# Group statistics and row constants of an attention block: each small float32 product of TensorE replaced by one float32r product over split columns

## The edit

The three products take a float32r matrix (`same_group_r`, `ones_r`) and four columns instead of two: the rounded parts of both images' columns, then the remainders. Each is one float32r product in place of a float32 one. VectorE splits the channels' means behind `bn_aggr` and the spreads behind `spread` (a copy and a subtraction each); GpSimd splits `const_terms` and copies the two matrices once. VectorE adds the halves when it reads a result: one half goes through `half_sum`, then an addition gives the value. In the mean, `dev` now waits for that sum.

```diff
@@ -202,6 +202,12 @@
         m_hi, m_lo = ([sb(f"{name}{i}", [P, P], F32R) for i in range(1 + PAIR)] for name in ("m_hi", "m_lo"))
         bk_rows = sb("bk_rows", [P, P])
         ones = sb("ones", [P, P])
+        ones_r, same_group_r = (sb(name, [P, P], F32R) for name in ("ones_r", "same_group_r"))
+        mean_parts, spread_parts, const_parts = (sb(name, [P, 2, PAIR], F32R) for name in ("mean_parts", "spread_parts",
+                                                                                         "const_parts"))
+        half_sum = sb("half_sum", [P, PAIR])
         u0 = sb("u0", [P, P + 1])
         fb0 = sb("fb0", [P, 1])
         wv_n = sb("wv_n", [P, PAIR, V_STEP])
...
@@ -443,7 +455,7 @@
             for c in range(CHUNKS):
                 nc.gpsimd.tensor_copy(dots[c][:, :, P], u0[:, P:P + 1].broadcast_to([P, PER])).then_inc(const_ready, 1)
                 row_products(0, c)
-            nc.gpsimd.memset(ones[:], 1.0).then_inc(ones_ready, 1)
+            nc.gpsimd.memset(ones[:], 1.0).then_inc(ones_step, 1)
             nc.gpsimd.memset(same_group[:], 1.0 / GSIZE).then_inc(consts_step, 1)
             pool.wait_ge(consts_step, 2)
             view = same_group[:].rearrange("p (g e) -> p g e", e=GSIZE)
@@ -453,7 +465,7 @@
             pool.wait_ge(consts_step, 3)
             nc.gpsimd.affine_select(out=view, in_=view, compare_op=ALU.is_ge, fill=0.0, base=GSIZE - 1,
                                     pattern=[[GSIZE, GROUPS], [0, GSIZE]], channel_multiplier=-1
-                                    ).then_inc(group_ready, 1)
+                                    ).then_inc(consts_step, 1)
 
             for c in range(CHUNKS):
                 cols = slice(c * COLS, (c + 1) * COLS)
@@ -469,10 +481,23 @@
             for n in range(SLOTS):
                 if n in dots_at:
                     row_products(*dots_at[n])
+                if n == TILES:
+                    pool.wait_ge(consts_step, 4)
+                    nc.gpsimd.tensor_copy(same_group_r[:], same_group[:]).then_inc(group_ready, 1)
+                    pool.wait_ge(ones_step, 1)
+                    nc.gpsimd.tensor_copy(ones_r[:], ones[:]).then_inc(ones_ready, 1)
                 if n in terms_at:
                     pair = terms_at[n]
                     pool.wait_ge(products_ready, pair + 1)
                     nc.gpsimd.tensor_tensor(const_terms[:], biases_qk[:].broadcast_to([P, PAIR]), products[:],
+                                            ALU.subtract).then_inc(const_step, 1)
+                    if pair:
+                        pool.wait_ge(*freed(("bias2", pair - 1, 0)))
+                    pool.wait_ge(const_step, 2 * pair + 1)
+                    nc.gpsimd.tensor_copy(const_parts[:, 0, :], const_terms[:]).then_inc(const_step, 1)
+                    pool.wait_ge(const_step, 2 * pair + 2)
+                    nc.gpsimd.tensor_tensor(const_parts[:, 1, :], const_terms[:], const_parts[:, 0, :].bitcast(F32),
                                             ALU.subtract).then_inc(bias_ready, 1)
                     nc.gpsimd.tensor_tensor(fb[:], nf[:], gn_a[:], ALU.mult).then_inc(bias_a_ready, 1)
                 if n in refine_at:
@@ -697,21 +722,30 @@
                                             ).then_inc(freed(use)[0], 1)
                 elif kind == "mean":
                     dve.wait_ge(aux_ready, u + 1)
-                    nc.vector.tensor_copy(gmean[:], row[:, :PAIR]).then_inc(gn_step, 1)
-                    nc.vector.tensor_tensor(dev[:], mv[s][:, :, 0], row[:, :PAIR], ALU.subtract
-                                            ).then_inc(freed(use)[0], 1)
+                    nc.vector.tensor_copy(half_sum[:], row[:, PAIR:2 * PAIR]).then_inc(half_step, 1)
+                    dve.wait_ge(half_step, 3 * s + 1)
+                    nc.vector.tensor_tensor(gmean[:], row[:, :PAIR], half_sum[:], ALU.add).then_inc(freed(use)[0], 1)
                     dve.wait_ge(*freed(use))
+                    nc.vector.tensor_tensor(dev[:], mv[s][:, :, 0], gmean[:], ALU.subtract).then_inc(gn_step, 1)
+                    dve.wait_ge(gn_step, s * GN_STEPS + 1)
                     nc.vector.tensor_tensor(dev_sq[:], dev[:], dev[:], ALU.mult).then_inc(gn_step, 1)
                     dve.wait_ge(gn_step, s * GN_STEPS + VAR_STEP)
-                    nc.vector.tensor_tensor(spread[:], dev_sq[:], mv[s][:, :, 1], ALU.add).then_inc(spread_ready, 1)
+                    nc.vector.tensor_tensor(spread[:], dev_sq[:], mv[s][:, :, 1], ALU.add).then_inc(spread_step, 1)
+                    dve.wait_ge(spread_step, 2 * s + 1)
+                    nc.vector.tensor_copy(spread_parts[:, 0, :], spread[:]).then_inc(spread_step, 1)
+                    dve.wait_ge(spread_step, 2 * s + 2)
+                    nc.vector.tensor_tensor(spread_parts[:, 1, :], spread[:], spread_parts[:, 0, :].bitcast(F32),
+                                            ALU.subtract).then_inc(spread_ready, 1)
                 elif kind == "var":
                     step = s * GN_STEPS + VAR_STEP
                     dve.wait_ge(aux_ready, u + 1)
-                    nc.vector.tensor_scalar(var_eps[:], row[:, :PAIR], GN_EPS, None, ALU.add).then_inc(gn_step, 1)
-                    nc.vector.tensor_scalar(half_var[:], row[:, :PAIR], GN_EPS, -0.5, ALU.add, ALU.mult
-                                            ).then_inc(freed(use)[0], 1)
-
-                    dve.wait_ge(gn_step, step + 1)
+                    nc.vector.tensor_scalar(half_sum[:], row[:, PAIR:2 * PAIR], GN_EPS, None, ALU.add
+                                            ).then_inc(half_step, 1)
+                    dve.wait_ge(half_step, 3 * s + 2)
+                    nc.vector.tensor_tensor(var_eps[:], row[:, :PAIR], half_sum[:], ALU.add).then_inc(freed(use)[0], 1)
+                    dve.wait_ge(*freed(use))
+                    nc.vector.tensor_scalar(half_var[:], var_eps[:], -0.5, None, ALU.mult).then_inc(gn_step, 1)
                     nc.vector.tensor_scalar(guess[:], var_eps[:].bitcast(I32), 1, None, ALU.logical_shift_right
                                             ).then_inc(gn_step, 1)
                     dve.wait_ge(gn_step, step + 2)
@@ -731,7 +765,9 @@
                                                    ALU.mult).then_inc(products_ready, 1)
                 elif kind == "bias2":
                     dve.wait_ge(aux_ready, u + 1)
-                    nc.vector.tensor_copy(shift[:], row[:, :PAIR]).then_inc(freed(use)[0], 1)
+                    nc.vector.tensor_copy(half_sum[:], row[:, PAIR:2 * PAIR]).then_inc(half_step, 1)
+                    dve.wait_ge(half_step, 3 * s + 3)
+                    nc.vector.tensor_tensor(shift[:], row[:, :PAIR], half_sum[:], ALU.add).then_inc(freed(use)[0], 1)
 
             def sum_products(s, c):
 
@@ -777,6 +813,13 @@
                     dve.wait_ge(bn_ready, g + 1)
                     nc.vector.bn_aggr(mv[b // PAIR][:, b % PAIR, :], bn[b][:].rearrange("p a b -> p (a b)")
                                       ).then_inc(mv_ready, 1)
+                    if b % PAIR == PAIR - 1:
+                        dve.wait_ge(mv_ready, b + 1)
+                        nc.vector.tensor_copy(mean_parts[:, 0, :], mv[b // PAIR][:, :, 0]).then_inc(mean_step, 1)
+                        dve.wait_ge(mean_step, b // PAIR + 1)
+                        nc.vector.tensor_tensor(mean_parts[:, 1, :], mv[b // PAIR][:, :, 0],
+                                                mean_parts[:, 0, :].bitcast(F32), ALU.subtract
+                                                ).then_inc(mean_parts_ready, 1)
 
 
             first_uses = dict(uses(-1, 0))
@@ -872,11 +915,13 @@
                 elif kind == "mean":
 
                     pe.wait_ge(group_ready, 1)
-                    pe.wait_ge(mv_ready, PAIR * (s + 1))
-                    last = nc.tensor.matmul(row[:, :PAIR], same_group[:], mv[s][:, :, 0], start=True, stop=True)
+                    pe.wait_ge(mean_parts_ready, s + 1)
+                    last = nc.tensor.matmul(row[:, :2 * PAIR], same_group_r[:], mean_parts[:].rearrange("p a b -> p (a b)"),
+                                            start=True, stop=True)
                 elif kind == "var":
                     pe.wait_ge(spread_ready, s + 1)
-                    last = nc.tensor.matmul(row[:, :PAIR], same_group[:], spread[:], start=True, stop=True)
+                    last = nc.tensor.matmul(row[:, :2 * PAIR], same_group_r[:],
+                                            spread_parts[:].rearrange("p a b -> p (a b)"), start=True, stop=True)
                 elif kind == "wT":
                     if s:
                         pe.wait_ge(wqs_ready, 1)
@@ -908,7 +953,8 @@
                 elif kind == "bias2":
                     pe.wait_ge(ones_ready, 1)
                     pe.wait_ge(bias_ready, s + 1)
-                    last = nc.tensor.matmul(row[:, :PAIR], ones[:], const_terms[:], start=True, stop=True)
```

(8 more changed lines are left out.)

## The computation

```python
def layer0(x):                                    # x: (4, 32, 32, 128), N = 1024 pixels an image
    q, k, v = x @ wq + bq, x @ wk + bk, x @ wv + bv
    o = softmax(q @ k.T * 128 ** -0.5) @ v        # for each image
    return o @ wp + bp + x

def layer1(x):
    g = x.reshape(4, 1024, 32, 4)
    mean, var = g.mean((1, 3), keepdims=True), g.var((1, 3), keepdims=True)
    h = ((g - mean) * rsqrt(var + 1e-3)).reshape(4, 1024, 128) * gamma + beta
    q, v, k = split(h @ w_qkv + b_qkv, 3)
    o = softmax(scale * (q @ k.T)) @ v
    return o @ w_out + b_out + x
```

## Baseline

| | |
|---|---|
| time, median of 3 runs | 282.74 us (282.65 to 283.03) |
| the profiled execution | 283.09 us; span 281.3 us |
| granted TensorE clock | 1.000 |
| busy: TensorE matmul (PE) | 277.0 us, 98% |
| busy: TensorE weight load (PEld, overlaps PE) | 236.0 us, 84% |
| busy: VectorE (DVE) | 228.8 us, 81% |
| busy: ScalarE (ACT) | 178.2 us, 63% |
| busy: GpSimd (POOL) | 83.3 us, 30% |
| chain of work that ended last | PE 98%; ACT, DVE and issue 0% each |

### Profiler output for the unedited kernel

The page is one execution under the profiler, slowest core; times in us unless marked ns, Lnnn a source line. Parts: engine busy times, 40 slices in busy tenths (PEclk is TensorE's granted clock), DMA queues, the critical chain, the costliest instruction groups (busy, mean ns, idle before and its releaser), DMA issues.

```text
span 281.3 us, 4513 instructions
## 1 busy us (share of the span) xinstructions
PE 277.0 (98%) x1575; PEld 236.0 (84%) x1575; DVE 228.8 (81%) x422; ACT 178.2 (63%) x331; POOL 83.3 (30%) x131
## 2 busy tenths in 40 slices
PE   8999999999999999999999999999999999999995
PEld 8788888888888888887888888888888888888894
DVE  1899978798887998988887998869688687869962
ACT  3698666756856765675656847467566657566641
POOL 1878406705265055801102015410100101010000
PEclk9999999999999999999999999999999999999999
DMA  6211221110010100102010010111202121011212
GB/s 177 47 40 26 51 36 41 38 35 5 0 41 0 37 4 0 39 2 37 0 40 0 4 34 3 36 41 24 52 0 40 38 40 39 10 27 40 57 31 64
DMA packets 12613, 8.97 MB, mean 32 GB/s; under 512 B 2672, under 2 KB 11632, under 8 KB 12592
## 3 DMA queue, kind: packets, MB, share of 16 engines
q0 software_dynamic: 1680, 3.96, 6.7%
q1 hardware_dynamic: 10480, 4.66, 6.1%
q10 hardware_dynamic: 432, 0.07, 0.1%
HBM read 6.56 MB, written 2.13 MB: 31 GB/s over the span
## 4 chain that ended last, share of the span: by engine, by line
PE 98%; ACT 0%; issue 0%; DVE 0%
PE scores L982 32%; PE y L1025 31%; PE pT L1000 20%; PE aux L945 4%; PE aux L929 3%; PE aux L924 2%; PE aux L860 1%; PE scores L950 1%; PE scores L1025 1%; PE aux L854 1%; PE pT L854 0%; PE aux L917 0%; PE aux L889 0%; ACT o_tok L579 0%; PE pT L945 0%; PE y L945 0%
## 5 line engine op out<-in xcount | busy, mean ns | idle before, releaser
L806 DVE TENSOR_SCALAR_CACHE_REDUCE nscores<-scores,c_all 128x1024 f32<-128x1024 f32 x64 | 82.0, 1281 | 23.3 <-PE scores L982 22.9
L634 ACT ACTIVATE pT_hi<-pT 128x512 fp32r<-128x512 f32 x128 | 69.3, 595 | 25.3 <-PE pT L1000 24.4
L820 DVE TENSOR_TENSOR pT_lo<-pT,pT_hi 128x512 fp32r<-128x512 f32 x128 | 81.9, 682 | 2.8 <-ACT pT_hi L634 2.6
L640 ACT ACTIVATE probs<-nscores,neg_max 128x1024 f32<-128x1024 f32 x64 | 74.0, 1156 | 1.6 <-DVE nscores L806 1.4
L1000 PE MATMUL pT<-ident,probs 128*128 128x128 f32 x512 | 66.7, 273 | 0.0
L1000 PEld LDWEIGHTS pT<-ident,probs 128*128 128x128 f32 x512 | 59.0, 142 | 5.6 <-issue 0.6
L1025 PE MATMUL y<-pT_hi,v_hi 128*128 128x512 f32 (+1 forms) x128 | 54.5, 426 | 0.0
L982 PE MATMUL scores<-r_hi,q_hi 128*128 128x512 f32 x128 | 51.7, 404 | 0.0
L982 PE MATMUL scores<-r_lo,q_hi 128*128 128x512 f32 x128 | 50.7, 396 | 0.0
L982 PE MATMUL scores<-r_hi,q_lo 128*128 128x512 f32 x128 | 50.2, 394 | 0.0
L1025 PE MATMUL y<-pT_lo,v_hi 128*128 128x512 f32 (+1 forms) x128 | 49.5, 386 | 0.0
(11 more groups left out here) (161 smaller groups left out, 290.5 us busy)
## 6 DMA issues: line engine op xcount, KB each, us to landing
inv_all<-inv_rows POOLq DMA_DIRECT2D x15, 256.0 KB, 4.2
x_in<-in_x_dram SPq DMA_DIRECT2D x8, 256.0 KB, 3.2
out_dram<-o_tok SPq DMA_DIRECT2D x7, 256.0 KB, 2.4
out_dram<-o_tok SPq DMA_DIRECT2D x2, 128.0 KB, 1.8
inv_rows<-inv_sum POOLq DMA_DIRECT2D x15, 2.0 KB, 8.3
w_in<-in_L_conv_w_qkv_dram SPq DMA_DIRECT2D x1, 192.0 KB, 3.1
w_in<-in_L_conv_wq_dram ACTq DMA_DIRECT2D x1, 64.0 KB, 2.8
w_in<-in_L_conv_wk_dram SPq DMA_DIRECT2D x1, 64.0 KB, 3.0
```

The costliest lines, as they stand in the source:

```text
L634: nc.scalar.activation(pT_hi[g % 2][:, PER * half:PER * (half + 1), P * q:P * (q + 1)], pT[half][:], ACT.Copy).then_inc(pT_hi_ready[half], 1)
L640: nc.scalar.activation(probs[n % PBUFS][:], nscores[n % 2][:], ACT.Exp, scale=-1.0, bias=neg_max[:, n:n + 1], accum_out=row_sum[:, n:n + 1 ...
L806: nc.vector.tensor_scalar(nscores[n % 2][:], scores[n % 2][:], c_all[:, n:n + 1], None, ALU.subtract, ALU.min, accum_out=neg_max[:, n:n + ...
L820: nc.vector.tensor_tensor(pT_lo[g % 2][:, rows, cols], pT[half][:], pT_hi[g % 2][:, rows, cols].bitcast(F32), ALU.subtract).then_inc(pT_lo ...
```

## On the chip

Run time went up by 0.82%.

| | before | after |
|---|---|---|
| time, median of 6 runs each | 282.88 us (282.65 to 283.29) | 285.23 us (284.92 to 285.75) |
| ratio, 95% interval | | 1.0082 (1.0072 to 1.0092) |
| span of the profiled execution | 281.3 us | 283.1 us |
| granted TensorE clock | 1.000 | 1.000 |
| PE, PEld busy | 277.0, 236.0 us | 276.6, 234.3 us |

What follows compares the result with a forecast made beforehand. TensorE was taken to set the end (98% of the chain of waits its own work), VectorE following closely where the change acts. Sum: -0.6 + 0.4 + 0.3 + 0.4 + 0.1 = +0.6 us; forecast 283.3 us, range 282.2 to 284.2.

Steps and rivals of the forecast that it cites:

- The gain: TensorE, six small products: one pass instead of two saves about half of 0.23 us, 0.1 us each, 0.6 us in all.
- The wait for `v_lo` at the second mean product: TensorE's mean product of the second pair: its 0.27 us wait grows by 0.4 us, from two operations behind `bn_aggr`.
- a stall of 0.1 us: TensorE at the first pair's mean product: perhaps 0.1 us lost.
- the mean's chain: VectorE's small dependent operations for the mean: four more at 0.19 us from start to start, 0.7 us longer.
- the delay of 0.3 us forecast for the second variance product: Second pair: the longer mean chain delays `nscores` and the q remainder that frees the variance product's bank, 0.3 us more.
- The read of `y` at the first pair: About 1 us of VectorE delay reaches this read, against 0.57 us of slack: TensorE stalls some 0.4 us.

## Afterwards

### Why the prediction was wrong

**The main cause.** The kernel became 2.35 us slower (285.23 against 282.88) because the lengthened VectorE chains behind the mean products came to lie over GpSimd's work on SBUF operands, and a VectorE operation on 128x2 elements then takes until GpSimd's is done: 1.93 us instead of 0.16 at the second pair, 0.98 instead of 0.16 at the first. With GpSimd's two pieces of work moved behind the chains, and everything else of the change kept, the kernel took 282.74 us, the time of the kernel before (282.84 beside it; ratio 0.9987 to 1.0006). With only the second pair's moved it took 283.52 us.

**The gain, forecast as 0.1 us for each of six products: right.** In the trace the next product starts 0.02 to 0.03 us behind a one-pass product that waited for nothing, where it started 0.14 us behind the first pass of two. With the two pieces of GpSimd's work moved, TensorE gained 0.1 us at each of five products. At the sixth, the second mean product, the distance fell from 0.24 to 0.13 us, behind the longer wait. In the changed kernel itself the second variance product's gain is lost in its wait.

**The wait for `v_lo` at the second mean product, forecast to grow by 0.4 us: right.** It went from 0.27 to 0.74 us, as two dependent operations of 0.2 us each now stand ahead of the read of `v_lo`; less the product's gain TensorE lost 0.34 us there. At the first pair's mean product a stall of 0.1 us was forecast, and none came: TensorE gained its 0.1 us.

**The step that failed: the mean's chain was priced as four more steps of 0.19 us, 0.7 us, with the length of each step taken from a place where no work of GpSimd's held VectorE.** The steps do cost that: with GpSimd's `r_lo` moved behind the second pair's chain they follow each other at 0.16 to 0.21 us, and then the delay of 0.3 us forecast for the second variance product is not even seen. But with `r_lo` in its place `dev_sq` alone took 1.77 us more. It comes 0.6 us behind the reciprocal `inv_sum`, and it is this reciprocal that wakes GpSimd: store, then `r_lo`. In the kernel before the short chain was through at 167.88 us, 0.58 us before `r_lo` was listed:

```profile
168.46 1.29 POOL L466 TENSOR_TENSOR r_lo<-r,r_hi 128x512 fp32r<-128x512 f32 x1
```

The longer chain ran into it. TensorE's wait ahead of the variance product became 1.9 us where 0.3 was forecast.

**The read of `y` at the first pair, forecast as a stall of 0.4 us from about 1 us of VectorE delay and 0.57 us of slack: the sizes were near, the cause was not length alone.** Against TensorE's own work the read came 0.9 us later than before, and TensorE lost 0.59 us. With the chain as long but GpSimd's split of the fourth image moved behind it, the read came as early as in the kernel before and the stall disappeared. So the longer chain delays the read only where it lies over GpSimd's `v_lo`. The kernel before had lost time there already (0.56 us in `dev_sq`; 0.82 us in `dev` after the change); but behind the end of `v_lo` one step was left to it, and four are left now. That the forecast came near without naming GpSimd is in part luck.

**What the trace before already showed.** `dev_sq` of the first pair had taken 0.72 us there, and ended with GpSimd's work:

```profile
102.29 1.29 POOL L541 TENSOR_TENSOR v_lo<-x_in,v_hi 128x512 fp32r<-128x512 f32 x1
...
102.87 0.72 DVE L704 TENSOR_TENSOR dev_sq<-dev 128x2 f32<-128x2 f32 x1
```

102.29 + 1.29 = 103.58, and 102.87 + 0.72 = 103.59. An operation whose longest is over four times its shortest at the same size was telling of a wait that no list of waits has. `products`, 128x2 elements as well, showed the same: 1.15 us at 117.37, up to 118.52, where GpSimd's `r_lo` ended at 118.50; its other execution took 0.21 us.

**How far the rule goes.** With each two-input operation replaced by two of one column and one tensor input, these passed while GpSimd worked (0.33 us for two), but the cast of two columns behind them took 1.02 us, and the kernel 284.76 us. In the kernel before, with two more GpSimd additions over its short chain, the time rose by about 0.4 us to 283.27 us. An operation that reads PSUM and SBUF was not stretched: `gmean`, from the bank and `half_sum`, took 0.16 us at 102.47, inside `v_lo` (102.35 to 103.63). By the Trainium skill (SBUF — State Buffer, Who interferes with whom) a VectorE instruction with two SBUF inputs contends with a GpSimd instruction that reads SBUF, and the one that issues first holds the ports for its whole length. The traces agree on the end: the stretched two-input operations ended within 0.05 us of the end of one of GpSimd's. Which issued first the recorded starts do not show: `dev_sq` is listed from 168.33 us, 0.61 us ahead of `r_lo`.

### What to carry to other kernels

Before a chain of small VectorE operations is lengthened, look at what GpSimd does in the microseconds behind it, and at what wakes GpSimd: a step that fits into 0.2 us cost up to 1.8 us more here, more than the 1.29 us recorded for the GpSimd operation that it met. Such a wait stood in the profile as a long busy time of a tiny operation, so compare the longest with the shortest duration of the same line. Where the chain must stay, moving the GpSimd work behind it by a semaphore can give the time back, as here 2.5 us (285.23 to 282.74).

### What the hardware showed that was not expected

- GpSimd's store `DMA_DIRECT2D` (0.76 us) did not stretch a VectorE operation with two SBUF inputs: `dev_sq` took 0.16 us inside it. The subtraction queued behind it (`r_lo`) did, and from at least 0.45 us ahead of its recorded start (168.49 against 168.94). In the kernel before `spread`, which ended 0.58 us ahead of that start, was not held.
- Between two GpSimd additions back to back, VectorE did get in: 0.41 us instead of the 1.6 us up to the end of the second.
- A cast of 128x2 elements with one SBUF input waited for GpSimd (1.02 us), while operations on 128x1 with a per-partition scalar did not (0.33 to 0.34 us for two).
